# Splitting the routing weights of the routed small experts into float32r part and rest, and spreading them with one float32r product

## The edit

`combT` now holds two parts of the routing weights: ScalarE's copy out of PSUM rounds them to float32r in rows 0 to 15, and VectorE then subtracts this from PSUM and writes the rest to rows 32 to 47. `expand` has its ones at both groups of rows (made as `marks` on GpSimd, cast on VectorE). One float32r product over 64 rows (partitions) replaces the fp32 product over 128 rows. At the start, VectorE casts `marks` ahead of the cast of w, and ScalarE, VectorE and TensorE wait for a second fill of `marks`.

```diff
--- before.py
+++ after.py
@@ -2470,6 +2470,8 @@
             parts[name] = (w_high[:, o:o + width], w_rest[:, o:o + width])
             o += width
         two = range(STREAMS)
+        REST = 32
+        marks = st.sbuf("marks", [P, PAIRS, 2, INTER])
         expand = st.sbuf("expand", [P, PAIRS, 2, INTER])
         cen, sq, n_ = ([st.sbuf(f"{n}{s}", [P, C]) for s in two] for n in ("cen", "sq", "n"))
         n_high, n_rest = ([st.sbuf(f"n_{n}{s}", [P, C]) for s in two] for n in ("high", "rest"))
@@ -2488,7 +2490,9 @@
         tanh_ready = st.sem("tanh_ready")
         comb_ready = st.sem("comb_ready")
         combT_ready = st.sem("combT_ready")
+        combT_high = st.sem("combT_high")
         combT_copied = st.sem("combT_copied")
+        expand_ready = st.sem("expand_ready")
         inner_ready = st.sem("inner_ready")
         silu_ready = st.sem("silu_ready")
         prod_ready = st.sem("prod_ready")
@@ -2508,13 +2512,15 @@
 
             @block.gpsimd
             def _(pool):
-                nc.gpsimd.memset(expand[:, :, :, :], 0.0).then_inc(const_step, 1)
+                nc.gpsimd.memset(marks[:, :, :, :], 0.0).then_inc(const_step, 1)
                 for s in two:
                     nc.gpsimd.memset(combT[s][:, :], 0.0).then_inc(const_step, 1)
                 pool.wait_ge(const_step, 3)
-                nc.gpsimd.affine_select(out=expand[:, :, :, :], in_=expand[:, :, :, :], compare_op=ALU.not_equal,
-                                        fill=1.0, base=0, pattern=[[-2, PAIRS], [-1, 2], [0, INTER]],
-                                        channel_multiplier=1).then_inc(const_step, 1)
+                for row in (0, REST):
+                    nc.gpsimd.affine_select(out=marks[:, :, :, :], in_=marks[:, :, :, :], compare_op=ALU.not_equal,
+                                            fill=1.0, base=-row, pattern=[[-2, PAIRS], [-1, 2], [0, INTER]],
+                                            channel_multiplier=1).then_inc(const_step, 1)
+                    pool.wait_ge(const_step, 4 if row == 0 else 5)
                 norm_pool_rstd(nc, pool, k, ns, 1, vareps[0][:, :], rstd[0][:, :])
                 pool.wait_ge(w_high_ready, 1)
                 nc.gpsimd.tensor_tensor(w_rest[:, :].bitcast(FP32R), w[:, :], w_high[:, :],
@@ -2527,7 +2533,7 @@
             @block.scalar
             def _(act):
                 act.sem_inc(silu_ready, 2)
-                act.wait_ge(const_step, 4)
+                act.wait_ge(const_step, 5)
 
                 def route(c, s):
                     act.wait_ge(logits_ready, c + 1)
@@ -2536,7 +2542,7 @@
 
                 def weights(c, s):
                     act.wait_ge(combT_ready, c + 1)
-                    nc.scalar.activation(combT[s][0:E, :], front_ps[0:E, :], ACT.Copy).then_inc(combT_copied, 1)
+                    nc.scalar.activation(combT[s][0:E, :].bitcast(FP32R), front_ps[0:E, :], ACT.Copy).then_inc(combT_high, 1)
 
                 def chunk(c, s, last):
                     for p in range(STEPS):
@@ -2601,6 +2607,10 @@
                         ch.wait(rank_count(nc, ch, gt[s][:, :, :, :], eq[s][:, :, :, :], rank[s][:, :, :]))
                         nc.vector.scalar_tensor_tensor(comb[s][:, :, :], rank[s][:, :, :], float(TOPK), so[s][:, :, :],
                                                        ALU.is_lt, ALU.mult).then_inc(comb_ready, 1)
+                    elif step == PAIRS:
+                        dve.wait_ge(combT_high, c + 1)
+                        nc.vector.tensor_tensor(combT[s][REST:REST + E, :].bitcast(FP32R), front_ps[0:E, :],
+                                                combT[s][0:E, :], ALU.subtract).then_inc(combT_copied, 1)
 
                 def chain(c):
                     return Chain(dve, dve_step, c, 6 + 2 * RANK_MARKS)
@@ -2627,9 +2637,11 @@
                     if not last:
                         ch.close()
 
+                dve.wait_ge(const_step, 5)
+                split_high(nc, marks[:, :, :, :], expand[:, :, :, :]).then_inc(expand_ready, 1)
                 split_high(nc, w[:, :], w_high[:, :]).then_inc(w_high_ready, 1)
                 ch = chain(0)
-                for step in range(7):
+                for step in range(STEPS):
                     front(step, 0, 0, ch)
                 with dve.Fori(0, TRIPS - 1) as trip:
                     for s in two:
@@ -2641,7 +2653,7 @@
             def _(pe):
                 pe.sem_inc(down_ready, 2)
                 pe.wait_ge(loaded, 16)
-                pe.wait_ge(const_step, 4)
+                pe.wait_ge(expand_ready, 1)
 
                 def front(step, c, s):
 
@@ -2681,8 +2693,8 @@
                     if p == 0:
                         pe.wait_ge(combT_copied, c + 1)
                     if not shared:
-                        nc.tensor.matmul(wts[:, :], expand[:, p, :, :].rearrange("e a i -> e (a i)"),
-                                         combT[s][:, :], start=True, stop=True).then_inc(inner_ready, 1)
+                        nc.tensor.matmul(wts[:, :], expand[0:2 * REST, p, :, :].rearrange("e a i -> e (a i)").bitcast(FP32R),
+                                         combT[s][0:2 * REST, :].bitcast(FP32R), start=True, stop=True).then_inc(inner_ready, 1)
 
                 def chunk(c, s, last):
                     for p in range(STEPS):
```

## The computation

```python
scores = sigmoid(xf @ gate_w.T)
s = scores + gate_bias
sg = s.reshape(T, N_GROUPS, E // N_GROUPS)         # 4 groups of 4
_, gidx = top_k(sg.max(axis=-1), TOPK_GROUPS)      # the 2 best groups
...
_, idx = top_k(s_masked, TOPK)                     # the 4 best experts in them
weights = take_along_axis(scores, idx, axis=1)
comb = zeros((T, E)).at[arange(T)[:, None], idx].add(weights)
h1 = einsum('td,eid->tei', xf, w1)
h3 = einsum('td,eid->tei', xf, w3)
h = silu(h1) * h3
y = einsum('tei,edi,te->td', h, w2, comb)
z = silu(xf @ ws1.T) * (xf @ ws3.T) @ ws2.T
return y + z
```

## Where the time went without the edit

| | |
|---|---|
| median of 3 executions | 6765.26 us (6760.82 to 6766.43) |
| span of the profiled execution, of which no other time was taken | 6758.0 us |
| PE, PEld, DVE, ACT busy over the span | 79%, 48%, 51%, 35% |
| stretch 6392 to 6461 us (two chunks): PE, DVE, ACT busy | 63.37, 44.02, 14.12 us of 69 |
| granted TensorE clock there | 1.00 of full speed |
| before the chunks: DVE cast of w, 128x3360 | 1.91 us |

### One profiled run, no edit

The page is one execution under the profiler, slowest core; times in us unless marked ns, Lnnn a source line. Parts: engine busy times, 40 slices in busy tenths (PEclk is TensorE's granted clock), DMA queues, the critical chain, the costliest instruction groups (busy, mean ns, idle before and its releaser), DMA issues. The chain is left out here.

```text
span 6758.0 us, 74695 instructions
## 1 busy us (share of the span) xinstructions
PE 5342.4 (79%) x22732; PEld 3272.6 (48%) x22780; DVE 3429.3 (51%) x7051; ACT 2356.2 (35%) x3851; POOL 1392.3 (21%) x1996
## 2 busy tenths in 40 slices
PE   7988889879999996799999830000688999997998
PEld 4444444546565655466666620000344666665555
DVE  5565656554545454211111479999434444335665
ACT  4555656324444441344544310000123333332221
POOL 2222222222222221111111125555102000000000
PEclk8988989879999996899999765555788999998999
DMA  1000000000000000000000120000100000000000
GB/s 44 1 1 1 1 1 1 2 3 0 0 0 0 0 0 28 0 0 0 0 0 0 52 109 0 0 0 0 40 11 9 0 0 0 0 0 11 0 0 25
DMA packets 16328, 57.58 MB, mean 9 GB/s; under 512 B 2128, under 2 KB 2384, under 8 KB 15184
## 3 DMA queue, kind: packets, MB, share of 16 engines
q1 hardware_dynamic: 16208, 56.11, 2.2%
HBM read 34.61 MB, written 21.50 MB: 8 GB/s over the span
## 5 line engine op out<-in xcount | busy, mean ns | idle before, releaser
L1951 PE MATMUL l2o_ps<-l2o_o,l2a_w 128*128 128x512 f32 x32 | 17.6, 677 | 832.0 <-DMA l2o_o<-l2a_o_scratch 817.6
L1467 PE MATMUL l1f_ps<-l1f_w_hg,l1f_w 128*128 128x512 f32 x1152 | 517.5, 592 | 0.0
L1391 DVE SCALAR_TENSOR_TENSOR l1f_wy<-l1f_ps,l1f_w,l1f_gs 128x512 f32<-128x512 f32 x128 | 96.1, 751 | 679.7 <-PE l1f_ps L1467 679.7
L1951 PEld LDWEIGHTS l2o_ps<-l2o_o,l2a_w 128*128 128x128 f32 x32 | 5.9, 206 | 842.4 <-DMA l2o_o<-l2a_o_scratch 818.3
L1286 ACT ACTIVATE l1f_w_hg<-l1f_ps,l1f_w 128x512 f32<-128x512 f32 x576 | 385.0, 693 | 74.0 <-PE l1f_ps L1467 62.2
L517 POOL TENSOR_TENSOR l0a_ga<-l0a_ga,l0a_y 128x512 f32<-128x512 f32 x128 | 169.7, 1327 | 798.0 <-ACT l0a_ga L430 660.2
L1467 PEld LDWEIGHTS l1f_ps<-l1f_w_hg,l1f_w 128*128 128x128 f32 x1152 | 218.1, 189 | 218.3 <-issue 207.3
L1131 PE MATMUL l1a_ps<-l1a_probs,l1a_vm 128*128 128x256 f32 x1024 | 309.0, 384 | 0.0
L1813 ACT ACTIVATE l2r_prod<-l2r_v 128x128 f32 (+1 forms) x64 | 27.9, 438 | 761.7 <-DVE l2r_states L1803 696.3
L970 DVE TENSOR_REDUCE l1a_mx<-l1a_ps 128x2 f32<-128x512 f32 (+1 forms) x384 | 232.4, 682 | 91.5 <-PE l1a_ps L1073 91.5
L2406 PE MATMUL l3a_ps<-l3a_qe,l3a_key 128*128 128x512 f32 x512 | 264.8, 599 | 16.5 <-ACT l3a_negT L2231 16.5
(11 more groups left out here) (508 smaller groups left out, 12632.0 us busy)
## 6 DMA issues: line engine op xcount, KB each, us to landing
x<-in_x SPq DMA_DIRECT2D x1, 4096.0 KB, 12.3
l2a_v_scratch<-l2p_v SPq DMA_DIRECT2D x16, 256.0 KB, 2.0
l2a_q_scratch<-l2p_q SPq DMA_DIRECT2D x16, 256.0 KB, 2.3
l2a_k_scratch<-l2p_k SPq DMA_DIRECT2D x16, 256.0 KB, 2.6
l2r_k<-l2a_k_scratch SPq DMA_DIRECT2D x8, 512.0 KB, 8.1
l2r_v<-l2a_v_scratch SPq DMA_DIRECT2D x8, 512.0 KB, 13.6
l2r_q<-l2a_q_scratch SPq DMA_DIRECT2D x8, 512.0 KB, 15.6
l2a_o_scratch<-l2r_q SPq DMA_DIRECT2D x8, 512.0 KB, 4.9
```

What stands on the lines that cost most here:

```text
L1467: mm = nc.tensor.matmul(bank[4 + e % 2][:, :], w2[:, e, j, :], hg[:, e % 2, j, :], start=j == 0, stop=j == FT - 1)
```

## Expected

TensorE was taken to bound each chunk from step 7's w2 product to the next chunk's step 4, VectorE the rest. 29 (15 chunks) + 2 (last) - 1 (`combT`) - 1 (start): about 29 us less, 6737 us, range 6714 to 6756.

## Timing with the edit

New time over old: 0.9966, so close to no change.

The changed kernel takes 6741.11 us, the median of 6 executions (6729.30 to 6743.11); the kernel before, run beside it, 6761.10 us (6757.34 to 6766.43). That is 20.0 us less; the ratio is 0.9966, with a 95% interval of 0.9954 to 0.9977, or 16 to 31 us less. The forecast was 29 us less and a time of 6737 us, counted from the 6765.3 us that the kernel before had shown in its first three executions.

A forecast was written before the change was run, and what follows sets the result against it.

The forecast's parts named there:

- Steps 5 to 7 give nothing: In all chunks but the last, VectorE's ranking bounds these steps, so the gain there becomes waiting for VectorE.
- Two switches of row count take back 0.36 us a product: On TensorE, a 64-row product between 128-row neighbours costs 0.18 us per switch, leaving 0.28 of 0.64 us in steps 1 to 3.
- A sum by steps, 1.9 us a chunk: Steps 0 to 4 of a chunk: 0.64, three times 0.28, and 0.46 us; 29 us less in 15 chunks.
- The last chunk and the start: Last chunk, without ranking: steps 1 to 7 give 2 us; cast and waits at the layer's start cost some 1 us once.
- The hand-over of the split weights costs 0 to 0.1 us a chunk: The subtraction after the copy into `combT` ends just when the h1 and h3 products are through; 1 us in the sum.
- The figure of 6737 us: Predicted time of the whole kernel, about 29 us less than before; chance of over 0.2% faster 0.76.

## Afterwards

### Why the prediction was right

**Main cause.** The time fell by 20.0 us (ratio 0.9966, 0.9954 to 0.9977) because the product that spreads the routing weights takes 0.42 us of TensorE's time instead of 0.86 in steps 0 to 4 of a chunk's nine, the part of each chunk that TensorE bounds; in steps 1 to 3 the w2 product behind it takes back 0.19 us of that. With float32r in those five steps alone the ratio was the same 0.9966 and the chunk the same 33.34 us; with float32r in steps 5 to 7 alone a chunk took 35.18 us or more, against 35.12 before, and the kernel took 0.9995 of its time before (0.9985 to 1.0004).

**Steps 5 to 7 give nothing: right, but not harmless.** The prediction said that VectorE's ranking bounds the chunk there and that a shorter product turns into waiting. The two runs just named show it. It had no cost for the longer waiting, and there was one, told below under what it missed.

**Two switches of row count take back 0.36 us a product: right, and the prediction hangs on it.** It read from a 64-row product in the trace of before that weight loads are not taken ahead across a change from 128 to 64 rows. On the chain of the changed kernel the product takes 0.42 us instead of 0.23, and the w2 product behind it 1.05 instead of 0.86: 0.38 us for the two. Cutting only the row count to 64, in the plain fp32 kernel, made an undisturbed chunk 1.38 us longer and the kernel 22.0 us slower; all 128 rows in the float32r product brought the two back to 0.24 and 0.86 us. By the Trainium skill (TensorE: Matmul & The Clock Gate, LDWEIGHTS (loading the stationary operand)) the time of a weight load follows its columns and not its rows, and the trace agrees: the load takes 0.18 us over 64 rows and 0.19 over 128. That bears on the load alone; where it may start is what cost time here.

**A sum by steps, 1.9 us a chunk: right in kind, somewhat large.** The parts were 0.28 us in each of steps 1 to 3, 0.64 in step 0, where the w2 product over 64 rows had a switch already, and 0.46 in step 4. On the chains they are 0.25 (0.86 and 0.86 to 0.42 and 1.05), 0.63 (0.86 and 1.05 to 0.42 and 0.86) and 0.42, together 1.80; the undisturbed chunk went from 35.12 to 33.34 us, 1.78 less, and every second one to about 33.45.

**The last chunk and the start: right in size for the first, too large for the second.** 2 us less were forecast behind the last copy into `combT` and 2.1 measured; 1 us more was forecast at the start of the layer and 0.3 measured.

**The hand-over of the split weights costs 0 to 0.1 us a chunk: right.** The subtraction on VectorE (0.68 us) ends 0.18 us before the weight load that waits for it, and with the subtraction left out the undisturbed chunk took the same 33.34 us.

**What it missed.** It reckoned with 27.5 to 28.5 us less for the 15 intervals between the copies into `combT`, and 23.0 were measured. About 2 us of the difference are the too large parts, and 2.7 us are a step that it did not have: the granted clock. The kernel before ran its chunks at the full level, 2.4 GHz, but for the first 4 us; the changed one fell to 1.2 GHz ten times, for 37 us in all. With the old fp32 product kept in steps 5 to 7, where TensorE waits for VectorE, no fall was left and the intervals summed to 501.17 us instead of 503.84. With it kept there and 128 rows elsewhere, against float32r in all steps over 128 rows, the layer went from 570.4 with eleven falls to 557.0 us with none. So in these traces, one of each kernel, the falls come with the shorter work in steps 5 to 7. They cost when the half level lasts into the steps that TensorE bounds: in the changed kernel one chunk of 35.27 us, against 33.47 without falls, makes up 1.8 of the 2.7 us. The Trainium skill (TensorE: Matmul & The Clock Gate, HAM oscillation — how this bites in real kernels) tells of loops in which TensorE waits for data, the clock is lowered in each wait and the next products start slow. The traces agree in kind and not in size: the waits of that page's loop last some 3 to 5 us and each lowers the clock, while here the waits for VectorE last at most 2.4 us and the clock fell ten times in 15 chunks.

**The figure of 6737 us: nearer than its sum, by luck.** It lies 4 us under the measured 6741.1 us although the gain was 9 us too large, as it was counted from 6765.3 us and the kernel before took 6761.1 us beside the changed one. (29 us from 6765.3 make 6736, 1 us less than was written.)

**Layer and kernel.** The last layer took 24.8 us less in the profiled execution, while the layers ahead, the same code, took 6.0 us more. Over the eight profiled executions of this study, one for each kernel, their end lies between 6142.4 and 6165.9 us; it goes with the time that TensorE was granted half its clock ahead of it (1653 to 1721 us, least in the two that ended by 6144, most in the one that ended last). Why that time differs from run to run stays open.

### What to carry to other kernels

A cheaper product pays only in the steps that its engine bounds, and it is worth asking there what its shape does to its neighbours: a product over fewer rows between full ones cost 0.38 us at 512 columns, more than half of what the cheaper type gave, and with the product padded by rows of zeros to 128 it took 0.24 us, as its neighbours do, and that cost was gone. Where TensorE waits for another engine anyway, it is worth trying to leave it its longer work: here saving in such steps gave no time and brought falls of the clock that were paid in the next steps. Compare a change of half a per cent by the layer that it touches, chunk by chunk, when the layers ahead vary by over 20 us.

### What the runs showed of the hardware that was not expected

- The granted clock falls in short waits. In the kernel before, with two waits for VectorE of 1.3 and 1.5 us a chunk, it stayed full over the 15 intervals but for their first 4 us; without the subtraction, with waits of up to 2.0 us, it fell nine times; in the changed kernel, with waits of up to 2.4 us and less work between them it fell ten times; with float32r over 128 rows in all steps, with up to 2.8 us, eleven times. With the fp32 product back in steps 5 to 7 of the last two the longest waits were 1.5 and 1.7 us, and no fall was left. Whether the length of a wait or the work between the waits decides is not shown. A chunk in which the half level lasted into the steps that TensorE bounds took 1.1 to 1.9 us longer.
- The price of a switch of row count on the chain, 0.19 us, is the same in fp32 (0.86 to 1.05 us) and in float32r (0.23 to 0.42 us): it goes by the switch, not by the length of the product.
